# One block for the whole kernel, no loops in its first two layers, LSTM weights turned later by products with the identity, and split products with Wg0

## The chip, the cores and the metric

The kernel runs on one core of a Trainium2 chip. Its time is the device time of one execution in microseconds (us), as the median of the runs. The engines of a core are TensorE (PE, with its weight loads as PEld), VectorE (DVE), ScalarE (ACT), GpSimd (POOL) and SyncE (SP), each with a queue of its own that it works off in order. They meet by semaphores.

## The reference

Sixty-four graphs of 128 nodes with 128 features in f32 go through four residual layers, each closed by a layer norm. `_L0` to `_L3` are told here in short:

```python
def reference(x, adj, ...):
    x = _layernorm(x + _L0_gnn_ref(...))   # A_hat @ x, @ W1.T + b1, batchnorm over all 8192 rows, relu,
                                           # @ W2.T + b2, batchnorm over all rows
    x = _layernorm(x + _L1_gnn_ref(...))   # diag(adj) @ x @ W[0] + triu(adj) @ x @ W[1] + tril(adj) @ x @ W[2] + bias
    x = _layernorm(x + _L2_gnn_ref(...))   # h = relu(adj @ (x @ Wg0 + bg0)); h = relu(adj @ (h @ Wg1 + bg1))
                                           # then LSTMs over windows of 1, 2, 3 and 4 nodes
    x = _layernorm(x + _L3_gnn_ref(...))   # attention over 256 edges with 4 heads, softmax by source node
    return x
```

The two batch norms need the statistics of all rows before any row can go on. So the first layer falls into two passes over all tiles with a stop behind each.

## The kernel before

A tile is four graphs, 512 columns; there are 16 (NT). The order of the work is written out by hand: every stage of a pipeline has a delay, and in step u each engine issues its stages for tile u - delay in the order of the list. `pipeline` (line 40) writes out the first steps and puts the rest into a loop of the engine (`Fori`), `in_turns` (line 65) writes out all.

The program has four blocks. At the end of a block all engines meet.

- The first block (lines 395 to 489) loads the adjacency, W1, the vectors and the edges' indices, makes the identity, the normalised adjacency hatT and the turned W1.
- The second (lines 528 to 715) is the hidden layer. Per tile TensorE mixes four graphs with hatT (line 613), ScalarE casts the sum to its high half (652), VectorE makes the low half (699), TensorE multiplies with W1 in three passes of split f32 for each half of the 256 hidden columns (622 to 624), ScalarE adds b1 into HP (657), VectorE takes bn_stats (704). Between tiles TensorE turns the small weights (597 to 601) and the seven LSTM weight parts of 128x512 (605), by transposes. ScalarE makes a part's high half (646), VectorE its low half (683). SyncE loads x into two slots, and a part of the weights per tile. Then come the sort of the edges, and for each of the two column halves one aggregate, root and affine, in turn (`batchnorm`).
- The third (lines 725 to 798) is the second layer: relu on ScalarE (738), a product in plain f32 with W2 (753), b2 added by VectorE into XS (790), bn_stats (794), and at the end the picked rows and one more batch norm.
- The fourth (from line 1663) has all the rest. The convolution starts with norm_y (943, ScalarE), four transposes by TensorE (915), the sum z0 and its norm (978, VectorE), the normalised rows by GpSimd (880), the high half by ScalarE (949), the low half by GpSimd (887), the mix with the three parts of the adjacency in three passes (925 to 927), a copy by ScalarE (959) and the product with W3 (935). The graph layers follow at step 18: mix with adjT (1034), copy of the sum (1069), product with Wg0 in plain f32 (1041), B0 added (1090), relu (1073), product with Wg1 (1050), bg1 added (1097), mix with adjT (1060), relu and split (1077, 1102). Then the recurrence (from 1276), the attention and the output.

## Time and profile before

| | us |
|---|---|
| median of 3 runs (lowest, highest) | 668.14 (666.86, 668.46) |
| the profiled execution | 667.29 |
| its span, first to last instruction | 665.6 |
| TensorE busy, share of the span | 614.6 (92%) |
| VectorE | 507.6 (76%) |
| ScalarE | 473.6 (71%) |
| GpSimd | 248.2 (37%) |
| mean granted clock of TensorE | 0.971 |

### The profile page before, as it was taken

The numbers are of one execution on the slowest core, as the hardware profiler recorded it, in microseconds if no ns is written. First come the engines' busy times: TensorE is split into PE (matmuls) and PEld (weight loads), VectorE is DVE, ScalarE is ACT, GpSimd is POOL, SyncE is SP. The second block draws the span as 40 slices with busy tenths as digits, with TensorE's granted clock in tenths as the row PEclk, the third lists the DMA queues.
The fourth block names the chain that finished last, engine by engine and source line by source line (L and its number), as shares of the span: only waits on it lengthen the run. The fifth ranks groups of instructions, "written<-read, shape, count | busy, mean of one in ns | idle before, by whom it ended". The sixth has DMA issues, their size and how long they took to land.

```text
span 665.6 us, 11712 instructions
## 1 busy us (share of the span) xinstructions
PE 614.6 (92%) x3790; PEld 523.5 (79%) x3790; DVE 507.6 (76%) x1360; ACT 473.6 (71%) x869; POOL 248.2 (37%) x319
## 2 busy tenths in 40 slices
PE   6987958999999998989989999999997999899994
PEld 5974428999978886867768999997776888678894
DVE  3975875888755556879777888878698988748995
ACT  3875845899874458777876777666568999665765
POOL 4123307998920003344444333333265766300000
PEclk9998987999999998999989999999998899899998
DMA  5541001111000000000000000000000000001122
GB/s 145 164 132 32 0 16 49 55 58 49 2 1 1 1 1 1 0 0 0 0 1 1 0 1 1 1 0 1 1 0 1 2 6 5 11 7 56 55 74 80
DMA packets 32782, 16.90 MB, mean 25 GB/s; under 512 B 1964, under 2 KB 32728, under 8 KB 32728
## 3 DMA queue, kind: packets, MB, share of 16 engines
q1 hardware_dynamic: 31672, 15.69, 8.1%
q8 instruction: 29, 0.48, 0.3%
q10 hardware_dynamic: 1056, 0.52, 0.3%
q14 instruction: 25, 0.20, 0.1%
HBM read 11.76 MB, written 4.46 MB: 24 GB/s over the span
## 4 chain that ended last, share of the span: by engine, by line
PE 60%; DVE 13%; ACT 6%; issue 4%; POOL 2%; DMA 0%; DVEq 0%; ACTq 0%; SPq 0%; POOLq 0%
PE banks L1276 24%; PE banks L935 6%; PE banks L1586 3%; DVE G L1325 3%; PE banks L1468 2%; PE banks L1060 2%; DVE S_c L1347 2%; PE banks L1599 2%; PE banks L1041 2%; PE banks L1457 2%; PE banks L925 2%; PE banks L927 2%; PE banks L926 2%; PE banks L1050 2%; PE banks L1034 2%
## 5 line engine op out<-in xcount | busy, mean ns | idle before, releaser
L1286 ACT ACTIVATE G<-banks,lstm_b 128x512 f32<-128x512 f32 (+1 forms) x252 | 154.3, 635 | 55.4 <-PE banks L1276 44.6
L1276 PE MATMUL banks<-T_hi,WT_hi 128*128 128x512 f32 (+2 forms) x252 | 96.6, 383 | 12.8 <-POOL T_lo L1250 10.5
L1250 POOL TENSOR_TENSOR T_lo<-G,T_hi 128x512 f32 (+2 forms) x36 | 49.5, 1376 | 130.0 <-DVE T_hi L1328 130.0
L1276 PE MATMUL banks<-T_lo,WT_hi 128*128 128x512 f32 (+2 forms) x252 | 95.4, 378 | 0.0
L1276 PE MATMUL banks<-T_hi,WT_lo 128*128 128x512 f32 (+2 forms) x252 | 95.3, 378 | 0.0
L1253 POOL TENSOR_TENSOR S_lo<-G,S_hi 128x512 fp32r<-128x512 f32 (+1 forms) x36 | 46.1, 1281 | 75.9 <-DVE S_hi L1330 75.9
L1276 PEld LDWEIGHTS banks<-T_hi,WT_hi 128*128 128x128 f32 x252 | 48.3, 192 | 23.2 <-issue 9.9
L1325 DVE TENSOR_TENSOR G<-G 128x512 f32<-128x512 f32 (+1 forms) x72 | 47.1, 655 | 14.4 <-ACT G L1292 13.5
L143 DVE BATCH_NORM_STATS2 n_st<-z 128x6 f32<-128x128 f32 x256 | 55.9, 281 | 2.2
L1276 PEld LDWEIGHTS banks<-T_hi,WT_lo 128*128 128x128 f32 x252 | 48.4, 192 | 8.6
L1276 PEld LDWEIGHTS banks<-T_lo,WT_hi 128*128 128x128 f32 x252 | 48.4, 192 | 7.6
L1276 PE MATMUL banks<-S_hi,WT_hi 128*128 128x512 f32 (+1 forms) x144 | 52.2, 362 | 0.0
L1276 PE MATMUL banks<-S_hi,WT_lo 128*128 128x512 f32 (+1 forms) x144 | 52.1, 362 | 0.0
L1276 PE MATMUL banks<-S_lo,WT_hi 128*128 128x512 f32 (+1 forms) x144 | 51.9, 361 | 0.0
L1292 ACT ACTIVATE G<-S_c 128x512 f32<-128x512 f32 (+1 forms) x72 | 41.6, 578 | 13.7 <-DVE S_c L1347 13.3
L1347 DVE TENSOR_TENSOR S_c<-G 128x512 f32<-128x512 f32 (+1 forms) x36 | 45.0, 1249 | 3.8
L935 PE MATMUL banks<-W3s,mixed 128*128 128x128 f32 x384 | 45.7, 276 | 0.0
L935 PEld LDWEIGHTS banks<-W3s,mixed 128*128 128x128 f32 x384 | 44.6, 193 | 0.0
L959 ACT COPY mixed<-banks 128x384 f32<-128x384 f32 x64 | 30.7, 480 | 15.8 <-PE banks L927 13.9
L1358 DVE TENSOR_TENSOR S_c<-G 128x512 f32<-128x512 f32 (+1 forms) x36 | 26.9, 746 | 19.5 <-ACT G L1286 19.5
L1339 DVE TENSOR_TENSOR G<-G,S_c 128x512 f32<-128x512 f32 (+1 forms) x36 | 35.0, 971 | 8.1 <-ACT G L1286 7.2
L1411 POOL TENSOR_SCALAR XS<-z,n_rs,n_sh 128x128 f32<-128x128 f32 x64 | 27.8, 448 | 33.1 <-DVE n_sh L165 33.1
(232 smaller groups left out, 1578.0 us busy)
## 6 DMA issues: line engine op xcount, KB each, us to landing
xs_c<-in_x_dram SPq DMA_DIRECT2D x16, 256.0 KB, 2.7
out_dram<-os_ SPq DMA_DIRECT2D x16, 256.0 KB, 2.3
xs_a<-in_x_dram SPq DMA_DIRECT2D x14, 256.0 KB, 3.1
Wn<-in_L_gnn_Wih_dram SPq DMA_DIRECT2D x4, 256.0 KB, 3.4
score_rows<-sT SPq DMA_DIRECT2D x64, 4.0 KB
Wn<-in_L_gnn_Whh_dram SPq DMA_DIRECT2D x3, 256.0 KB, 2.7
xs_a<-in_x_dram ACTq DMA_DIRECT2D x2, 256.0 KB, 3.7
eT<-score_rows SPq DMA_DIRECT2D x2, 128.0 KB, 2.0
```

Of the source, the lines that this page charges most:

```text
L143: dve.bn_stats(self.st[:, s, b, :], z[:, b, :]).then_inc(self.stats_done, 1)
L935: ins = pe.matmul(pO[s][:, P * b:P * b + P], mixed[:, s, k, b, :], W3s[:, k, :], start=(k == 0), stop=(k == 2))
L959: act.copy(mixed[:, s, :, b, :], pMx[b][:, 0:3 * P].rearrange("p (k i) -> p k i", k=3)).then_inc(mixed_done, 1)
L1250: pool.tensor_tensor(ts.windows(H_lo), h.rearrange("p (w b) -> p w b", b=GB), ts.windows(H_hi).bitcast(F32), ALU.subtract).then_inc(lo_don ...
L1253: pool.tensor_tensor(cols(S_lo[:, ts.place, :], ts), h, cols(S_hi[:, ts.place, :], ts).bitcast(F32), ALU.subtract).then_inc(lo_done, 1)
L1276: ins = pe.matmul(cols(ts.banks[g], ts), w, h, start=(i == 0), stop=(i == len(parts) - 1))
L1286: act.activation(cols(G[:, ts.slot, g, :], ts), cols(ts.banks[g], ts), ACT.Tanh if g == G_ else ACT.Sigmoid, bias=lstm_b[:, 4 * ts.pi + g: ...
L1292: act.activation(cols(G[:, ts.slot, G_, :], ts), cols(S_c[:, ts.place, :], ts), ACT.Tanh).then_inc(tanh_done, 1)
L1325: dve.tensor_tensor(h, cols(G[:, ts.slot, O, :], ts), cols(G[:, ts.slot, G_, :], ts), ALU.mult).then_inc(h_done, 1)
L1339: dve.tensor_tensor(f_, f_, cell, ALU.mult).then_inc(fc_done, 1)
L1347: dve.tensor_tensor(cell, f_, i_, ALU.add).then_inc(cell_done, 1)
L1411: pool.tensor_scalar(XS[:, TB * t + b, :], z2[:, s, b, :], n2.rs[:, s, b:b + 1], n2.sh[:, s, b:b + 1], ALU.mult, ALU.add).then_inc(x3_done, 1)
```

## The change

All four blocks become one, and the engines no longer meet between them; semaphores carry each wait that is needed. `pipeline` is gone, and all stages are written out with `in_turns`. In particular:

- hatT is made ahead of W1's low half. x has four slots (X_SLOTS) in the hidden layer. The edges' indices are loaded behind x's fourth tile.
- The seven LSTM parts are loaded when the hidden layer has read its last x tile. TensorE turns them by products with the identity: three behind the second layer's last product, one at the convolution's step 0, two at step 1, one at step 2. ScalarE copies each whole to WT, and GpSimd splits them in the graph layers. The first gate product waits for that. The small weights are turned behind the last hidden tile, by transposes.
- bn_stats of the hidden layer comes one step earlier, and both halves' batch norm goes in one chain (`affine`).
- In the convolution the first three tiles are turned by products with the identity. The first tile's rows are normalised and split by VectorE, and mixed in two pairs (`first_mix`).
- The product with Wg0 is made of three passes of split f32. For that VectorE makes a low half of the mixed sum (`agg_low`), and the layers' later stages are one step later.

The diff, cut to its core:

```diff
+PARTS = 2 * SKIPS - 1
+X_SLOTS = 4
...
-def pipeline(eng, n, stages, straight=0):
...
-                    def lstm_weights(k):
-                        if k >= 2:
-                            sp.wait_ge(part_ps, k + 1)
-                        w = Wih[k:k + 1] if k < SKIPS else Whh[k - SKIPS + 1:k - SKIPS + 2]
-                        sp.dma_start(Wn[:, k, :, :], w.rearrange("p (g r) d -> r (p g) d", r=P)).then_inc(lw_in[k % 2], 16)
...
-                    def turn_weights(t, s, j, at):
-                        part = turned_at(t)
-                        if part is None:
-                            return
-                        if part >= 2:
...
-                    def lstm_high(t, s, j, at):
-                        part = turned_at(t)
-                        if part is not None and part >= 2:
-                            act.wait_ge(part_ps, part + 1)
-                            act.copy(WT_hi[:, part - 2, :], pLW[part % 2][:, :]).then_inc(lw_hi, 1)
...
+        def affine(dve, link, mv, aff, gamma, beta, aff_ok):
+
+            link(dve.reciprocal(aff[:, :, 1], aff[:, :, 0]))
+            link(dve.tensor_tensor(aff[:, :, 2], gamma, aff[:, :, 1], ALU.mult))
+            link(dve.tensor_tensor(aff[:, :, 1], mv[:, :, 0], aff[:, :, 2], ALU.mult))
+            dve.tensor_tensor(aff[:, :, 3], beta, aff[:, :, 1], ALU.subtract).then_inc(aff_ok, 1)
...
+                dve.tensor_scalar(hatT[:, :], pA[:, P:2 * P], deg[:, 5:6], None, ALU.mult).then_inc(hat_ok, 1)
+                dve.tensor_tensor(W1T_lo[:, :], pW[:, 0:2 * P], W1T_hi[:, :].bitcast(F32), ALU.subtract)
...
+            def loads(sp):
+                def load(t, s, j, at):
+                    if t >= X_SLOTS:
+                        sp.wait_ge(mix_done, t - X_SLOTS + 1)
+                    if t >= 2:
+                        load_x(sp, xs_a[:, t % X_SLOTS], x_in_a[t % X_SLOTS], t)
...
+                sp.wait_ge(mix_done, NT)
+                for k in range(PARTS):
+                    w = Wih[k:k + 1] if k < SKIPS else Whh[k - SKIPS + 1:k - SKIPS + 2]
+                    sp.dma_start(Wn[:, k, :, :], w.rearrange("p (g r) d -> r (p g) d", r=P)).then_inc(lw_in, 16)
...
+                def stats(t, s, j, at):
+                    for k in range(2):
+                        dve.wait_ge(hp_done, 2 * t + k + 1)
+                        dve.bn_stats(st1[:, k, t, :], HP[:, k, ds(t * TC, TC)]).then_inc(stat_done, 1)
+                in_turns(NT, [(0, low), (1, stats), (0, vectors), (0, count_lower)])
+                dve.wait_ge(stat_done, 2 * NT)
+                for k in range(2):
+                    dve.bn_aggr(mv1[:, k, :], st1[:, k, :, :]).then_inc(var_done, 1)
+                dve.wait_ge(root_done, 1)
+                affine(dve, link, mv1, aff1, vec[:, V_G1:V_G1 + 2], vec[:, V_BE1:V_BE1 + 2], aff1_ok)
+                dve.wait_ge(turned_ps, 1)
...
+                def turn_weights(part):
+                    if part >= 5:
+                        pe.wait_ge(weights_sb, part - 1)
+                    for g in range(4):
+                        ins = pe.matmul(pTurn[part][:, P * g:P * g + P], Wn[:, part, g, :], ident[:, :], start=True, stop=True)
+                    ins.then_inc(weights_ps, 1)
...
+                def turn_others(t, s, j, at):
+                    if t < 3:
+                        for part in ((3,), (4, 5), (6,))[t]:
+                            turn_weights(part)
...
+                def take(part):
+                    act.wait_ge(weights_ps, part + 1)
+                    act.copy(WT[:, part, :], pTurn[part][:, :]).then_inc(weights_sb, 1)
+                act.wait_ge(picked_ps, 1)
+                act.copy(picked_rows[:, :, :], pPick[:, 0:EC * P].rearrange("p (c n) -> p c n", c=EC)).then_inc(picked_sb, 1)
+                for part in range(AT_ONCE - 1):
+                    take(part)
+                act.wait_ge(var_done, 1)
+                act.activation(aff2[:, 0:1], mv2[:, 1:2], ACT.Sqrt, bias=eps[:, 0:1]).then_inc(root_done, 1)
+                take(AT_ONCE - 1)
+
+                def take_before(t, s, j, at):
+                    if t == 0:
+                        take(3)
+
+                def take_after(t, s, j, at):
+                    if t == 0:
+                        take(4)
+                    if t == 1:
+                        take(5)
+                        take(6)
+                return [(1, take_before)], [(1, take_after)]
...
                         pe.wait_ge(z0_done, 1)
                     for b in range(TB):
-                        ins = pe.transpose(pTr[:, P * b:P * b + P], yT[:, s, P * b:P * b + P], ident[:, :])
+                        rows, to = yT[:, s, P * b:P * b + P], pTr[:, P * b:P * b + P]
+                        ins = pe.matmul(to, rows, ident[:, :], start=True, stop=True) if t < 3 else pe.transpose(to, rows, ident[:, :])
                     ins.then_inc(tr_done, 1)
 
+                def first_mix(t, s, j, at):
+                    if t == 0:
+                        pe.wait_ge(weights_sb, 3)
+                        pe.wait_ge(picked_sb, 1)
+                        pe.wait_ge(first_lo, 1)
+                        mix_rows(t, s, range(2))
+                        pe.wait_ge(lo_done, 1)
+                        mix_rows(t, s, range(2, TB))
+
                 def mix(t, s, j, at):
-                    pe.wait_ge(lo_done, t + 1)
-                    for b in range(TB):
+                    if t:
+                        pe.wait_ge(lo_done, t + 1)
+                        mix_rows(t, s, range(TB))
+
+                def mix_rows(t, s, rows):
+                    for b in rows:
                         if late(t):
                             pe.wait_ge(mixed_done, TB * t + b - 3)
...
+                return [(4, product), (3, mix), (2, first_mix), (0, turn)]
 
...
+                def first_high(t, s, j, at):
+                    if t == 0:
+                        act.wait_ge(x1_done, 2)
+                        act.copy(x1_hi[:, s, 0:2, :], x1[:, s, 0:2, :]).then_inc(first_hi, 1)
+                        act.wait_ge(x1_done, TB)
+                        act.copy(x1_hi[:, s, 2:TB, :], x1[:, s, 2:TB, :]).then_inc(hi_done, 1)
+
...
+                def first_rows(t, s, j, at):
+                    if t == 0:
+                        dve.wait_ge(n0.sh_done, 1)
+                        for b in range(TB):
+                            dve.tensor_scalar(x1[:, s, b, :], z0[:, s, b, :], n0.rs[:, s, b:b + 1], n0.sh[:, s, b:b + 1],
+                                              ALU.mult, ALU.add).then_inc(x1_done, 1)
+                        for q, (ready, done) in enumerate(((first_hi, first_lo), (hi_done, lo_done))):
+                            half = slice(2 * q, 2 * q + 2)
+                            dve.wait_ge(ready, 1)
+                            dve.tensor_tensor(x1_lo[:, s, half, :], x1[:, s, half, :], x1_hi[:, s, half, :].bitcast(F32),
+                                              ALU.subtract).then_inc(done, 1)
...
+                def split(t, s, j, at):
+                    if t < PARTS:
+                        if t == 0:
+                            pool.wait_ge(weights_sb, PARTS)
+                        pool.tensor_copy(WT_hi[:, t, :], WT[:, t, :]).then_inc(high_chain, 1)
+                        pool.wait_ge(high_chain, t + 1)
+                        pool.tensor_tensor(WT_lo[:, t, :], WT[:, t, :], WT_hi[:, t, :].bitcast(F32), ALU.subtract).then_inc(lw_split, 1)
...
+                    pe.wait_ge(agl_done, t + 1)
                     if late(t):
                         pe.wait_ge(h1p_done, t - 1)
-                    pe.matmul(pH1[s][:, :], Wg0s[:, :], ag[:, s, :], start=True, stop=True).then_inc(g0_done, 1)
+                    pe.matmul(pH1[s][:, :], Wg0_hi[:, :], ag_hi[:, s, :], start=True, stop=False)
+                    pe.matmul(pH1[s][:, :], Wg0_lo[:, :], ag_hi[:, s, :], start=False, stop=False)
+                    pe.matmul(pH1[s][:, :], Wg0_hi[:, :], ag_lo[:, s, :], start=False, stop=True).then_inc(g0_done, 1)
...
-                return [(0, mix1), (3, prod2), (1, prod1), (4, mix2)]
+                return [(0, mix1), (4, prod2), (2, prod1), (5, mix2)]
...
+                def agg_low(t, s, j, at):
+                    dve.wait_ge(ag_done, t + 1)
+                    dve.tensor_tensor(ag_lo[:, s, :], pAg[s][:, :], ag_hi[:, s, :].bitcast(F32), ALU.subtract).then_inc(agl_done, 1)
...
                 def visit(ts, prev):
+                    if isinstance(ts.n, int) and ts.n == 0:
+                        pe.wait_ge(lw_split, PARTS)
...
-                in_turns(NT, conv + after(LAYERS_AT, layers))
+                in_turns(NT, conv + turn_others + after(LAYERS_AT, layers))
...
+                layers, conv = after(LAYERS_AT, layers_act(act)), conv_act(act)
+                in_turns(NT, layers + conv[:-2] + take_before + conv[-2:-1] + take_after + conv[-1:])
...
```

On TensorE, at the start of the hidden layer, this stood before (pLW is the bank for turned weights, pMix that of the mixed tile, pHid that of the hidden tile):

```order
L597 MATMUL pLW<-ident,W2n 128x128 x2
L597 MATMUL pLW<-ident,Wlin_n 128x128
L597 MATMUL pLW<-ident,Wval_n 128x128
L622 MATMUL pHid<-agg_hi,W1T_hi 128x512
L623 MATMUL pHid<-agg_lo,W1T_hi 128x512
L624 MATMUL pHid<-agg_hi,W1T_lo 128x512
L622 MATMUL pHid<-agg_hi,W1T_hi 128x512
L623 MATMUL pHid<-agg_lo,W1T_hi 128x512
L624 MATMUL pHid<-agg_hi,W1T_lo 128x512
L613 MATMUL pMix<-hatT,xs_a 128x128 x4
L599 MATMUL pLW<-ident,Wout_n 128x128
L601 MATMUL pLW<-adjT,ones 128x128
```

And now (all banks have one name):

```order
L608 MATMUL banks<-hatT,xs_a 128x128 x8
L619 MATMUL banks<-agg_hi,W1T_hi 128x512
L620 MATMUL banks<-agg_lo,W1T_hi 128x512
L621 MATMUL banks<-agg_hi,W1T_lo 128x512
L619 MATMUL banks<-agg_hi,W1T_hi 128x512
L620 MATMUL banks<-agg_lo,W1T_hi 128x512
L621 MATMUL banks<-agg_hi,W1T_lo 128x512
L608 MATMUL banks<-hatT,xs_a 128x128 x4
```

The turns of W2, Wlin, Wval and Wout and the product with ones have left the place between the first tiles.

On ScalarE, from the picked rows and the second root to the copies of the mixed rows (n_sd is a layer norm's root, L959 the copy), before:

```order
L742 COPY picked_rows<-pPick 128x256
L744 ACTIVATE aff<-mv,eps 128x1
L725 UNCONDITIONAL_BRANCH
L1703 UNCONDITIONAL_BRANCH
L943 ACTIVATE yT_c<-XS,aff 128x512 x2
L153 ACTIVATE n_sd<-n_mv,eps 128x4
L943 ACTIVATE yT_c<-XS,aff 128x512
L949 CAST x_hi<-x 128x512
L153 ACTIVATE n_sd<-n_mv,eps 128x4
L943 ACTIVATE yT_c<-XS,aff 128x512
L959 COPY mixed<-banks 128x3x128 x4
L949 CAST x_hi<-x 128x512
```

Now, from behind the second root (WT is a copied weight part, L968 and L970 are the first tile's two high halves, L988 is the copy of the mixed rows):

```order
L963 ACTIVATE yT_c<-XS,aff 128x512 x2
L788 COPY WT<-banks 128x512
L130 ACTIVATE n_sd<-n_mv,eps 128x4
L788 COPY WT<-banks 128x512
L968 CAST x_hi<-x 128x256
L970 CAST x_hi<-x 128x256
L963 ACTIVATE yT_c<-XS,aff 128x512
L130 ACTIVATE n_sd<-n_mv,eps 128x4
L788 COPY WT<-banks 128x512 x2
L963 ACTIVATE yT_c<-XS,aff 128x512
L988 COPY mixed<-banks 128x3x128 x4
L978 CAST x_hi<-x 128x512
```

Four weight parts stand between the convolution's first activations and the first tile's copy of mixed rows, two of them behind the second root of the layer norm; the second tile's high half (L978) comes behind that copy.

On TensorE, one step of the graph layers, before:

```order
L1060 MATMUL banks<-adjT,gs 128x128 x4
L1034 MATMUL banks<-adjT,XS 128x128 x4
L1050 MATMUL banks<-Wg1s,h 128x128 x4
L1041 MATMUL banks<-ag,Wg0s 128x512
L1060 MATMUL banks<-adjT,gs 128x128 x4
L1034 MATMUL banks<-adjT,XS 128x128 x4
```

And now:

```order
L1113 MATMUL banks<-adjT,gs 128x128 x4
L1085 MATMUL banks<-adjT,XS 128x128 x4
L1103 MATMUL banks<-Wg1s,h 128x128 x4
L1092 MATMUL banks<-ag_hi,Wg_hi 128x512
L1093 MATMUL banks<-ag_hi,Wg_lo 128x512
L1094 MATMUL banks<-ag_lo,Wg_hi 128x512
L1113 MATMUL banks<-adjT,gs 128x128 x4
```

The product with Wg0 is three records in place of one, with the same work before and behind it.

## Rows read from the trace of the kernel before

**Rows 1.** Timeline, hidden layer: start us, us, engine line operation, output<-input, count [idle before].

```profile
7.64 3.75 PE L613 MATMUL pMix<-hatT,xs_a 128*128 128x128 f32 x16 [0.64 <-PEq L403]
...
11.51 0.69 PE L597 MATMUL pLW<-ident,W2n 128*128 128x128 f32 x2
...
17.78 0.59 ACT L652 CAST agg_hi<-pMix 128x512 fp32r<-128x512 f32 x1 [0.20 <-PE pMix L613]
...
18.97 1.05 PE L613 MATMUL pMix<-hatT,xs_a 128*128 128x128 f32 x8
...
19.86 0.60 PE L605 MATMUL pLW<-ident,Wn 128*128 128x128 f32 x4
...
46.95 0.69 DVE L699 TENSOR_TENSOR agg_lo<-pMix,agg_hi 128x512 fp32r<-128x512 f32 x1 [0.72 <-ACT agg_hi L652]
...
48.61 0.59 ACT L652 CAST agg_hi<-pMix 128x512 fp32r<-128x512 f32 x1 [0.20 <-PE pMix L613]
...
50.89 0.59 ACT L652 CAST agg_hi<-pMix 128x512 fp32r<-128x512 f32 x1 [0.20 <-PE pMix L613]
```

**Rows 2.** Waits, 14 to 56 us: who for whom, us in total, times, longest.

```profile
PEld pMix L613 <- DMA xs_a<-in_x_dram: 3.1, 3, 1.8
```

**Rows 3.** Timeline, from the first stage's end to the second layer.

```profile
52.12 3.65 DVE L704 BATCH_NORM_STATS2 st<-HP 128x6 f32<-128x512 f32 x6
...
55.80 0.59 DVE L494 BATCH_NORM_AGGREGATE mv<-st 128x2 f32<-128x96 f32 x1
...
59.72 0.16 DVE L500 TENSOR_TENSOR aff<-vec,aff 128x1 f32<-128x1 f32 x1
...
60.41 2.22 ACT L738 ACTIVATE hr<-HP,aff 128x512 f32<-128x512 f32 x3 [1.31 <-PEq L528]
...
61.28 1.22 PE L753 MATMUL pOut_b<-hr,W2T 128*128 128x512 f32 x1 [4.84 <-ACT hr L738]
```

**Rows 4.** Busy time by window: width, PE, PEld, DVE, ACT, POOL, granted clock, DMA, GB/s.

```profile
61.20:64.50 3.30, 3.22 (x4) 1.46 (x5) 0.00 (x0) 2.14 (x4) 3.22 (x5) 0.55 0.53 159
95.00:108.50 13.50, 8.62 (x31) 7.38 (x32) 6.51 (x36) 5.92 (x13) 6.32 (x12) 0.50 0.21 60
259.00:260.00 1.00, 1.00 (x4) 0.81 (x3) 0.97 (x3) 0.69 (x2) 0.36 (x1) 0.50 0.00 0
```

**Rows 5.** Timeline, second layer and the convolution's first activation.

```profile
87.15 0.75 DVE L790 TENSOR_SCALAR XS<-pOut_b,vec 128x512 f32 x1
...
88.87 0.75 DVE L790 TENSOR_SCALAR XS<-pOut_b,vec 128x512 f32 x1
...
90.27 0.61 PE L759 MATMUL pPick<-A_sb,srcT 128*128 128x128 f32 x4
...
92.10 0.59 DVE L494 BATCH_NORM_AGGREGATE mv<-st 128x2 f32<-128x96 f32 x1
92.78 0.29 ACT L744 ACTIVATE aff<-mv,eps 128x1 f32<-128x1 f32 x1 [1.49 <-DVEq L495]
...
94.35 1.52 ACT L943 ACTIVATE yT_c<-XS,aff 128x512 f32<-128x512 f32 x2 [1.28 <-PEq L725]
```

**Rows 6.** Timeline, first and third tile's first mix in the convolution.

```profile
103.17 0.69 PE L925 MATMUL banks<-splitT_hi,x_hi 128*128 128x384 f32 x1 [2.13 <-POOL x_lo L887]
...
116.11 0.42 PE L925 MATMUL banks<-splitT_hi,x_hi 128*128 128x384 f32 x1
```

**Rows 7.** Chain that ended last, graph layers: start us, us, what.

```profile
202.14 0.86 PE banks L1041 x2
203.00 0.89 PE banks L1060 x8
...
206.54 0.89 PE banks L1060 x8
```

**Rows 8.** Timeline, TensorE: first gate product, and one after an idle stretch.

```profile
246.63 0.48 PE L1276 MATMUL banks<-T_hi,WT_hi 128*128 128x512 f32 x1
...
258.21 0.50 PE L1276 MATMUL banks<-T_hi,WT_hi 128*128 x1 [2.95 <-POOL T_lo L1250]
```

More of the change, by code:

```diff
@@ L24 @@
 SKIPS = 4
-STEPS = 4
+PARTS = 2 * SKIPS - 1
+X_SLOTS = 4
 GROUPS = 4
@@ L287, in adj_resnorm_kernel @@
     with Scope(nc) as top:
-        sb = top.sb
+        sb, sem = top.sb, top.sem
+        all_banks = top.ps("banks", [P, 8 * TC])
+        BANK = [all_banks[:, TC * i:TC * i + TC] for i in range(8)]
         eps = sb("eps", [P, 1])
```

771 lines of the change are left out of this document (375 added, 396 removed).

## The prediction

> **What bounds the kernel now.** I read the timeline first, since the change touches only the start, and there asked for each stage which engine's next instruction never waits; then the stretches between stages, where TensorE is idle; then the granted clock there; last the chain of waits in the graph layers.
>
> In the first stage (hidden layer) the cast of the mixed tile comes at 48.61 and 50.89, a period of 2.28 us [rows 1]. TensorE fills it: four f32 products with hatT (eight records) from 18.97 to 19.86, 0.89 us, which leaves 1.39 for six split passes, 0.23 each. But from the cast of 17.78 to that of 50.89 pass 33.11 us for twelve tiles, where 12 x 2.28 is 27.36. The other 5.75 us are seven turned LSTM parts in TensorE's queue and late x tiles (3.1 us of waits for them, [rows 2]).
>
> Between the stages TensorE stands: bn_stats ends at 52.12 + 3.65 = 55.77, two chains of variance, root and affine follow one behind the other (the first aggregate at 55.80, the last small operation at 59.72), relu starts at 60.41, and the first product of the second layer at 61.28 [rows 3]. There the granted clock is 0.55 in the first 3.3 us [rows 4]. The second layer then runs at 1.72 us per tile (87.15 to 88.87), which TensorE sets; its last product ends at about 90.3, where the pick begins, and the next block's first activation comes at 94.35 [rows 5]. From 95 to 108.5 the clock is 0.50 [rows 4], and the first tile goes the long way over GpSimd, so that the first mix starts at 103.17 and the third at 116.11 [rows 6]. From there TensorE has no gap in the convolution. The graph layers have a period of 3.54 us (203.00 to 206.54), also TensorE's, 0.86 of it the product with Wg0 [rows 7]. The recurrence and the rest are not touched.
>
> **The change, part by part.** I write every sum as the shift of an event against before.
>
> *Start, -1.4.* hatT is made ahead of W1T_lo and there is no block border, so the first mix starts at about 7.0, not 7.64 (-0.6) [rows 1]. The W2, Wlin, Wval turns at 11.51 (0.7) and W_out's with its neighbour (0.35, my estimate from half of the former) go out of the queue, with some 0.1 of waiting. That is -1.8. The first sixteen records take 3.75 us, where eight take 0.89 later [rows 1], so the clock is still low at their end, and more of the first hidden tile may now run at half speed: +0.4 of its 1.4.
>
> *First stage, -5.75.* No LSTM part is turned, loaded or split there, x has four slots in place of two and its loads have no 256 KB weight loads beside them. So I take the bare period for all tiles. What hides the loads is a lead of three tiles, 6.8 us. Cover gone, it costs at most the 3.1 us of [rows 2]. The rank on VectorE (once, 0.7 us) has a tile of slack. Sum -7.15.
>
> *Affine, -2.55.* bn_stats comes one step earlier, so 0.4 goes at the end. Both columns share one chain: two aggregates of 0.59, one root of 0.29 with hand-overs, four small operations (0.8 from the root's end at 93.07 to 94.35 [rows 5] without the border), and no border (0.5, from 59.88 to 60.41): 2.5 us from the last bn_stats to relu, where 60.41 - 55.77 is 4.64 [rows 3]: -2.15. Meanwhile TensorE turns the small weights too, beside the sorting of the edges as before, so its idle time before the second layer falls to about 1 us. Sum -9.7.
>
> *Clock in the second layer, -1.5.* From 61.28 to 90.27 are 29.0 us, 16 x 1.72 is 27.5. With so short an idle time I expect the full clock. If it drops still, the 1.5 are lost. The copies of the edges on ScalarE (0.75) and of small weights on VectorE (0.4 and 0.6) stand in queues with 0.2 and 0.3 us of free time per tile, but each has about 0.9 us of slack by the two banks. Sum -11.2.
>
> *Turn of the weights and start of the convolution, +0.2.* ScalarE now has the picked rows and two copies of 128x512 (0.59 each, the duration of the cast in [rows 1]) ahead of the second root. The second of them waits for eight identity products and is done at about last product + 2.85, while the aggregate at 92.10 let the root go at 92.78, 2.3 behind [rows 5]: +0.65. The border between the small operations and 94.35 gives 0.4 back. Sum -11.0: the first activation of the convolution at 83.35.
>
> *First tile, -1.0.* Before, from the first activation: first mix +8.8, third mix +21.8 [rows 5, 6]. Now VectorE does the rows and both halves of the split in pairs. The bounds of its four 128x128 operations, which no row shows, are 0.5 and 1.4 us (one bn_stats of 128x512, as many elements and read only, takes 0.61 [rows 3]); I take 0.8. Then the first mix starts at about +6. But this gain of 2.8 is mostly not passed on. ScalarE's queue has two more weight copies (1.2 us) behind the second tile's root and ahead of the fourth tile's activation and of the copies of the mixed rows: these start at about +11.5, and the second tile's high half comes behind them, so GpSimd's low half and the second mix come at +15.5 by my count and the third at +20.8, where it was +21.8. Bounds: 0 (ScalarE later by 1 us) and -2.8. The second order excerpt shows this queue. Sum -12.0. The product with the identity takes 1.05 for four (eight records) against 0.60 for four transposes at full clock [rows 1], +0.45 for each of seven parts and three tiles; they lie where TensorE would wait for ScalarE.
>
> *Graph layers, -2.5.* The product with Wg0 is three split passes at 0.23, 0.70, instead of 0.86 [rows 1, 7]: 16 x 0.16 = 2.5. VectorE gets one more operation like the 0.69 of [rows 1] per tile, the fourth, 2.8 in all, of a period of 3.38; each stage now has one more step between it and what it waits for, so I cost this at nothing. If its queue should set the pace, the 2.5 go. The head and tail of the layers gain a step, filled with other tiles' products. GpSimd splits the seven parts where it was idle, in fourteen operations that have some 45 us until the first gate product: nothing.
>
> Sum: -1.4 - 5.75 - 2.55 - 1.5 + 0.2 - 1.0 - 2.5 = -14.5. The profiled execution of before is 667.29 us with a span of 665.6, so it gives 652.8; the median of the runs is 668.14, and with it I forecast 653.6.
>
> **Clock and transposes.** Row first: from 95 to 108.5, with three tiles turned by transposes and idle stretches between, the clock stays at 0.50, the level of 1.2 GHz [rows 4]. One idle stretch of 2.95 us, at 258.21 [rows 8], was followed by 0.50 at 259 [rows 4]. Behind the change the longest idle stretch there is about 2.3 us, between the last identity product and the first activation's end.
> The Trainium skill (TensorE: Matmul & The Clock Gate, PE-mode transpose) states that the full clock does not engage for transpose-mode, which does not count as busy in the same way; by it a product with the identity does count, and the full clock would be kept. The trace agrees as far as it goes (0.50 over those 13.5 us), but idle time explains it as well. By the rule the sum stands; without it, the next rival holds.
>
> **The rivals.** *The clock falls at the turn to the convolution.* For it: 2.3 us of idle time is near the 2.95 that sufficed. Against: the stretch is filled with products on both sides. Then first mix (2.1 us more at half clock), the turns and the first product run as before: some 3.5 us, 657.1.
>
> *Less is gained because another engine takes over in the first stage or the layers.* VectorE is busy 1.9 of 2.28 us per tile in the first stage (0.69 and two bn_stats of 0.61 [rows 1, 3]), with bn_stats now a step earlier and so ahead of the next low half; in the layers 2.8 of 3.38. Against: in both I find each wait met in time, by 0.05 us in the first stage. Price: 0.1 per tile in the first stage and the 2.5 of the layers, 4 us: 657.6.
>
> *More is gained.* If the first mix at +6 is passed on in full (-1.8), and the start loses nothing to the low clock (-0.4), it is 651.4. For it: only the estimate of ScalarE's order stands against.
>
> *Slower than before.* The clock, once at 0.50 at the turn to the convolution, stays there much longer than the 13.5 us of before, since ScalarE's weight copies hold TensorE up between its bursts. Each us at half clock in this stage, where TensorE sets the pace, loses half a us, so from 29 us of it beyond before's the gain is gone; at 40 us more the time is 653.6 + 20 = 673.6. Against: before, with more idle time, the clock came back at 108.5 and stayed.
>
> **How the numbers follow.** Forecast 0.60; clock falls 0.17; another engine 0.10; more gained 0.09; slower 0.03; 0.01 that it comes out within 0.3% (2 us, about what a measurement can tell from no change). The range 650.0 to 658.5 takes in the three middle rivals. Faster 0.96, same 0.01, slower 0.03.
>
> **What would show it.** A period of 2.28 us from the fourth cast to the sixteenth with no wait for x; relu at about 50.7; clock 1.00 in the second layer's first 3 us, its first product at 51.5; first activation at 83.35; first mix about 6 us behind it and the third about 20.8; copies of weights on ScalarE between them; a period of 3.38 in the layers; the first gate product at about 232, not 246.63 [rows 8]. It is wrong if that last event is not 13 to 16 us earlier, or if anything behind it takes another time than before.

## The result, and the profile of the changed kernel

The changed kernel takes 652.14 us (median of four executions, 651.78 to 654.48) where the kernel before takes 668.3 (four, 666.86 to 669.37). The ratio is 0.9767, 95% interval 0.9737 to 0.9797: faster, by 16.2 us of the medians. The forecast was 653.6 with a range of 650.0 to 658.5. The profiled execution is the slowest of the four, 654.48 with a span of 651.6; the other three have spans of 649.6 to 649.8. So its trace is 14.0 us shorter than that of before (665.6), and about 2 us of the gain have to be looked for in what differs between executions of one kernel. A second set of runs ("again" below) gives 0.9787 (0.9744 to 0.983), 15.0 us of the medians: the gain is there each time, but whether it is more than 2% is not settled by the second one alone.

From the page: busy time of TensorE and the chain that ended last.

```profile
span 651.6 us, 11703 instructions
...
PE 611.2 (94%) x3846; PEld 527.3 (81%) x3846; DVE 516.8 (79%) x1371; ACT 475.0 (73%) x869; POOL 258.4 (40%) x330
...
PE 73%; DVE 13%; ACT 7%; issue 4%; POOL 1%; DMA 1%; DVEq 0%; ACTq 0%; SPq 0%; POOLq 0%
```

TensorE's instructions now make up 73% of the chain. The timeline of the changed kernel from the first product to the second layer, columns as in [rows 1]:

```profile
6.84 3.79 PE L608 MATMUL banks<-hatT,xs_a 128*128 128x128 f32 x16
...
16.03 0.59 ACT L648 CAST agg_hi<-banks 128x512 fp32r<-128x512 f32 x1 [0.20 <-PE banks L608]
...
43.47 0.59 ACT L648 CAST agg_hi<-banks 128x512 fp32r<-128x512 f32 x1 [0.20 <-PE banks L608]
...
46.55 1.40 DVE L680 BATCH_NORM_STATS2 st<-HP 128x6 f32<-128x512 f32 x2 [0.28 <-ACT HP L653]
...
47.98 1.03 DVE L684 BATCH_NORM_AGGREGATE mv<-st 128x2 f32<-128x96 f32 x2
...
49.05 0.30 ACT L657 ACTIVATE aff<-mv,eps 128x2 f32<-128x2 f32 x1 [1.83 <-DVE mv L684]
...
50.18 2.22 ACT L776 ACTIVATE hr<-HP,aff 128x512 f32<-128x512 f32 x3 [0.83 <-DVE aff L451]
...
51.14 1.10 PE L741 MATMUL banks<-hr,W2T 128*128 128x512 f32 x2 [1.30 <-ACT hr L776]
```

The fourth cast is at 16.03 (17.78 before) and the sixteenth at 43.47 (50.89): twelve tiles take 27.44 us, 2.287 each. One chain of small operations leads from the statistics' end at 47.95 to relu at 50.18, 2.23 us where it was 4.64. TensorE waits 1.30 before the second layer.

The turn to the convolution, on TensorE and ScalarE:

```profile
78.68 0.61 PE L754 MATMUL banks<-A_sb,srcT 128*128 128x128 f32 x4
...
82.70 1.52 ACT L963 ACTIVATE yT_c<-XS,aff 128x512 f32<-128x512 f32 x2
...
89.32 0.41 PE L937 MATMUL banks<-splitT_hi,x_hi 128*128 128x384 f32 x1 [0.75 <-DVE x_lo L1025]
...
92.40 1.06 PE L749 MATMUL banks<-ident,Wn 128*128 128x128 f32 x8
93.50 0.58 ACT L788 COPY WT<-banks 128x512 f32<-128x512 f32 x1 [1.07 <-PE banks L749]
...
94.69 1.61 ACT L988 COPY mixed<-banks 128x384 f32<-128x384 f32 x4
...
98.23 0.44 PE L937 MATMUL banks<-splitT_hi,x_hi 128*128 128x384 f32 x1
...
103.49 0.45 PE L937 MATMUL banks<-splitT_hi,x_hi 128*128 128x384 f32 x1
```

From the convolution's first activation (82.70) it is 6.6 us to the first mix, 12.0 to the copies of the mixed rows, 15.5 to the second mix and 20.8 to the third. In the table by window (columns as in [rows 4]) both stretches that were at 0.55 and 0.50 before have the full clock:

```profile
51.10:54.40 3.30, 3.26 (x8) 1.61 (x9) 1.23 (x2) 3.27 (x5) 0.00 (x0) 1.00 0.59 167
82.70:96.20 13.50, 10.46 (x80) 9.94 (x81) 8.46 (x42) 7.99 (x17) 3.03 (x5) 1.00 0.20 59
```

In the graph layers the chain shows a period of 3.38 (186.89 to 190.27), with three passes of 0.23 in place of the 0.86 of [rows 7], and the first gate product comes at 231.19, where it was 246.63 [rows 8]:

```profile
186.20 0.23 PE banks L1092
186.43 0.23 PE banks L1093
186.66 0.23 PE banks L1094
186.89 0.89 PE banks L1113 x8
...
190.27 0.89 PE banks L1113 x8
```
```profile
231.19 0.48 PE L1335 MATMUL banks<-T_hi,WT_hi 128*128 128x512 f32 x1
```

That is a shift of -15.44 us. But at the span's end it is -14.0: between the first gate product and the end about 1.5 us are given back, in code that the change does not touch.

### The profile page after: what moved, and what is told of

Read it like the earlier page. It is cut to its first block, busy times and chain, and to the rows that moved or that the text cites. A ratio compares the mean times of both kernels' runs of the same rounds, so it can differ in the third digit from the quotient of the medians.

```text
span 651.6 us, 11703 instructions
## 1 busy us (share of the span) xinstructions
PE 611.2 (94%) x3846; PEld 527.3 (81%) x3846; DVE 516.8 (79%) x1371; ACT 475.0 (73%) x869; POOL 258.4 (40%) x330
## 4 chain that ended last, share of the span: by engine, by line
PE 73%; DVE 13%; ACT 7%; issue 4%; POOL 1%; DMA 1%; DVEq 0%; ACTq 0%; SPq 0%; POOLq 0%
PE banks L1335 25%; PE banks L952 7%; PE banks L741 4%; PE banks L1645 3%; DVE G L1384 3%; PE banks L608 2%; PE banks L1527 2%; PE banks L1113 2%; DVE S_c L1406 2%; PE banks L1516 2%; PE banks L1658 2%; PE banks L1103 2%; PE banks L1085 2%; PE banks L937 2%; PE banks L939 2%
## 5 line engine op out<-in xcount | busy, mean ns | idle before, releaser
L1406 DVE TENSOR_TENSOR S_c<-G 128x512 f32<-128x512 f32 (+1 forms) x36 | 43.7, 1215 | 4.5 <-DVE G L1403 0.9
L1417 DVE TENSOR_TENSOR S_c<-G 128x512 f32<-128x512 f32 (+1 forms) x36 | 26.6, 740 | 19.2 <-ACT G L1345 19.2
L988 ACT COPY mixed<-banks 128x384 f32<-128x384 f32 x64 | 30.4, 480 | 11.4 <-PE banks L939 9.6
```

The costliest lines, as they stand in the source:

```text
L988: act.copy(mixed[:, s, :, b, :], pMx[b][:, 0:3 * P].rearrange("p (k i) -> p k i", k=3)).then_inc(mixed_done, 1)
L1406: dve.tensor_tensor(cell, f_, i_, ALU.add).then_inc(cell_done, 1)
```

## The experiments

Each kernel is the changed one with one edit more. I use four distances, since they don't hold the variation of what lies before or behind them: A, from the pick to the convolution's first activation; B, from there to the first copy of mixed rows; C, from there to the third mix; D, from the pick to the first gate product. E, from the first gate product to the last activation, is code that no kernel here touches. All in us, each from one profiled execution; the time is the median of all executions, and their number stands behind it. E runs to the start of the last group of activations. The ratio is to executions of the kernel before that ran beside that kernel: their medians were 671.52, 667.02 and 668.66 in the three later sets, so times of different sets are not to be subtracted. The edits ran in these sets: all transposed, first tile by GpSimd, one f32 product and two slots (671.52); weights transposed, turns in the first stage, again, and all transposed with the last part later (667.02); the others (668.66).

| kernel | time (n) | ratio to before, 95% | A | B | C | D | E |
|---|---|---|---|---|---|---|---|
| before | 668.3 (4) | 1 | 4.08 | 10.2 | 21.8 | 156.4 | 414.5 |
| changed | 652.14 (4) | 0.9767 (0.9737-0.9797) | 4.02 | 12.0 | 20.8 | 152.5 | 416.0 |
| changed, again | 652.03 (4) | 0.9787 (0.9744-0.983) | 4.03 | 12.0 | 20.8 | 152.7 | 412.1 |
| all transposed | 649.5 (4) | 0.9702 (0.9643-0.9761) | 3.45 | 10.6 | 19.3 | 150.6 | 413.8 |
| weights transposed | 651.06 (1) | | 3.45 | 12.1 | 20.9 | 152.3 | 413.3 |
| tiles transposed | 649.22 (4) | 0.9698 (0.9648-0.9748) | 4.02 | 11.0 | 19.8 | 151.7 | 417.0 |
| weights transposed, three parts twice | 656.7 (1) | | 3.98 | 11.5 | 20.3 | 152.2 | 417.1 |
| first tile by GpSimd | 656.14 (4) | 0.9817 (0.9753-0.9881) | 4.02 | 14.3 | 23.1 | 155.1 | 412.1 |
| one f32 product | 656.22 (4) | 0.9803 (0.9735-0.9871) | 4.02 | 12.0 | 20.8 | 154.9 | 413.9 |
| two slots | 654.15 (4) | 0.9781 (0.9718-0.9845) | 4.02 | 12.0 | 20.8 | 152.8 | 412.1 |
| turns in the first stage | 656.42 (1) | | 4.03 | 12.0 | 20.8 | 152.6 | 416.1 |
| two slots and loads | 652.89 (1) | | 4.02 | 12.0 | 20.8 | 152.8 | 413.0 |
| tiles transposed, last part later | 649.82 (4) | 0.9713 (0.9664-0.9761) | 4.03 | 9.8 | 18.7 | 150.4 | 414.3 |
| all transposed, last part later | 648.66 (6) | 0.9724 (0.9691-0.9756) | 3.45 | 9.8 | 18.6 | 149.8 | 416.1 |

A to D repeat within 0.3 us where the code in them is the same. The times alone would not have told these edits apart: E alone spreads over 5 us. No kernel here puts a block's end, a loop or the two chains of the batch norm back, so what those parts of the change are worth is read from distances alone.

### Transposes in place of products with the identity

```
-  pe.matmul(pTurn[part][:, P * g:P * g + P], Wn[:, part, g, :], ident[:, :], start=True, stop=True)
+  pe.transpose(pTurn[part][:, P * g:P * g + P], Wn[:, part, g, :], ident[:, :])
...
-  ins = pe.matmul(to, rows, ident[:, :], start=True, stop=True) if t < 3 else pe.transpose(to, rows, ident[:, :])
+  ins = pe.transpose(to, rows, ident[:, :])
```

> The changed kernel, but the seven weight parts and the first three tiles are turned by transposes instead of products with the identity. Theory 1 (transposes do not hold the clock): the granted clock falls to 0.50 at the turn to the convolution, as in the kernel before, and stays there for several us; the first activation of the convolution (82.70) comes 0.3 to 0.8 us later, the first mix (89.32) some 2 us later, the first gate product (231.19) 3 to 3.5 us later, time about 655.5. Theory 2 (idle time decided the clock, not the kind of product): the clock stays at 1.00, the first mix comes within 0.3 us of 89.32 or earlier, since four transposes take 0.6 where four products with the identity take about 1; first gate product within 0.5 us of 231.19, time 652.

The clock did fall once, but to no lasting effect, and the first mix came not 2 us later but 6.1 us behind the first activation, against 6.6. D is 1.9 us shorter. So neither theory held as written: theory 1 missed the time, theory 2 missed the fall. TensorE in this kernel, then its window:

```profile
79.31 1.47 PE L749 MATMUL banks<-ident,Wn 128*128 128x128 f32 x12
...
83.18 0.66 PE L914 MATMUL banks<-ident,yT_c 128*128 128x128 f32 x4 [2.39 <-ACT yT_c L963]
```
```profile
84.00:88.00 4.00, 3.07 (x15) 2.46 (x13) 3.49 (x18) 1.94 (x5) 0.00 (x0) 0.57 0.22 66
```

Three parts are turned in 1.47 us by 12 records, where 24 records take 2.84. A is 0.57 shorter for it, and 2.39 us of idle time follow in place of 1.60. Which of the two, the kind of product or the idle time, brought the clock down needed the next runs.

> The changed kernel, only the seven weight parts turned by transposes; the first three tiles still by products with the identity. Theory 1 (ScalarE's copies wait for the turned parts, so 0.45 us more for each part turned by identity products delays the copies of the mixed rows): nearly the whole gain of the run with both transposed: pick to first activation of the convolution 3.45 (4.02 in the changed kernel), first copy of mixed rows 10.5 to 11 behind that activation (12.0 there), third mix 19.4 to 19.8 (20.8 there). Theory 2 (the turn of the first tiles, which the layer norm's chain waits for, carries it): first activation 3.45 behind the pick, but the third mix still at 20.3 or more.

A is 3.45 as theory 1 says, C is not: 20.9, as theory 2 says. The clock is again 0.50 within 84 to 88 us, and TensorE is busy for nearly all of the window, where with everything transposed it was busy for 3.07 us of it:

```profile
84.00:88.00 4.00, 3.92 (x22) 3.55 (x21) 2.49 (x14) 1.18 (x3) 0.00 (x0) 0.57 0.22 66
```

> The changed kernel, only the first three tiles turned by transposes; the weight parts by products with the identity. The clock was 0.50 for some 3.4 us just behind the turn (from 84 or 85 us) in the three runs whose weight parts were transposed, and 1.00 there in the six others. Theory 1 (the weight parts' transposes bring the clock down there): 1.00 at 82 to 96 us; pick to first activation 4.02, third mix 19.8 to 20.4 behind that activation (20.8 in the changed kernel), time 651. Theory 2 (any transposes there do): 0.50 behind the turn, third mix at 21 or more.

Theory 1: the clock stays at 1.00, and C falls by 1.0 us to 19.8. The time is lower than 651, at 649.22, but its executions lie 6 us apart (647.64 to 653.8).

To part idle time from transposes, the first three weight parts were turned twice by transposes, so that TensorE works as long as in the changed kernel:

```
-  for g in range(4):
+  for g in list(range(4)) * 2 if part < AT_ONCE else range(4):
```

> The changed kernel with weight parts and, unlike it, each of the first three parts turned twice by transposes, so that TensorE works as long as with products with the identity (2.9 us) and then waits as short (1.6 us, against 2.4 with single transposes). First tiles by products with the identity. Theory 1 (transposes themselves bring the clock down): 0.50 from 84 or 85 us on, as in the three runs. Theory 2 (the idle time of 2.4 us does): 1.00 there.

```profile
80.06 2.78 PE L749 MATMUL banks<-ident,Wn 128*128 128x128 f32 x24
...
84.47 1.16 PE L914 MATMUL banks<-ident,yT_c 128*128 128x128 f32 x8 [1.62 <-ACT yT_c L963]
```
```profile
84.00:88.00 4.00, 3.04 (x25) 2.83 (x26) 1.94 (x10) 1.93 (x4) 0.00 (x0) 1.00 0.09 26
```

Transposes for 2.78 us, then 1.62 us idle: the clock is 1.00, theory 2. With this run, none of the ten profiled executions whose idle time there is 1.6 us shows a fall, and all three with 2.39 us do. But the doubled transposes are the only one of these runs that has transposed weight parts and the short idle time together, and it is one execution. In the second layer the same idle time of 1.30 us is followed by a fall in some executions and not in others (below). So the run speaks against transposes as the cause, and doesn't prove idle time.

Its C of 20.3 beside 20.9 with single transposes puts the price of the fall at 0.6 us, about what the shorter turn gains in A; without the fall the transposed weight parts gain 0.5 in C as well (20.3 against 20.8). With everything transposed the fall seems to cost nothing: the first mix comes at 6.11 us with it, and at 6.12 without it (tiles transposed). There TensorE had idle time in that stretch (3.07 us busy of 4.00), with the first tiles turned by products it had nearly none (3.92).

### The first tile by GpSimd again

```
-  if t == 0: return          (apply0 and low on GpSimd)
+  apply0(0), low(0) on GpSimd at step 1; first_rows on VectorE left out
-  act.copy(x1_hi[:, s, 0:2, :], ...), act.copy(x1_hi[:, s, 2:TB, :], ...)
+  act.copy(x1_hi[:, s, :, :], x1[:, s, :, :]).then_inc(hi_done, 1)
```

> The changed kernel, but the first tile's rows and low half are made by GpSimd in one piece again and the high half by ScalarE in one piece. Theory 1 (the prediction: ScalarE's weight copies hold up the copies of the mixed rows, so an early first mix is hardly passed on): first mix 2.5 to 3.5 us later than 89.32, third mix (103.49) at most 1.3 us later, first gate product within 1.3 us of 231.19, time 652.1 to 653.4. Theory 2 (it is passed on): third mix and first gate product 2.5 us or more later, time 655.

Theory 2 in kind, with a size a little under its 2.5: the first mix comes 8.9 us behind the first activation (6.6 in the changed kernel, +2.3), B is 2.3 longer, C is 2.3 longer, D 2.6. Here is why ScalarE's queue did not hide it:

```profile
90.01 1.27 POOL L872 TENSOR_TENSOR x_lo<-x,x_hi 128x512 fp32r<-128x512 f32 x1 [0.73 <-ACT x_hi L969]
...
91.42 0.41 PE L938 MATMUL banks<-splitT_hi,x_hi 128*128 128x384 f32 x1 [3.07 <-ACT WT L788]
...
95.56 0.59 ACT L788 COPY WT<-banks 128x512 f32<-128x512 f32 x1 [4.26 <-PE banks L749]
```

The first mix needs GpSimd's low half, which ends at 91.28; that the row names a copy of ScalarE, ended 0.02 us later, is the profile's guess among several waits. ScalarE then waits 4.26 us for the turned seventh part. That turn stands behind the first mix in TensorE's queue, so whatever delays the first mix delays the copy of that part, and with it all that stands behind on ScalarE. In the changed kernel the same wait is still 1.07 (its row at 93.50 above).

### The last part's copy later

```
   def take_after(t, ...): if t == 1: take(5)
-                                     take(6)
+  def take_last(t, ...): if t == 0: take(6)      (delay 3, behind copy_mixed and high)
```

> First three tiles turned by transposes, weight parts by products with the identity, and ScalarE's copy of the seventh part behind the first tile's copies of the mixed rows. Theory 1 (ScalarE waits 1.07 us for the seventh part ahead of these copies, and 0.6 for the copy itself): first copy of mixed rows about 10 us and third mix 18.3 to 19 behind the first activation, clock 1.00 there, time 650. Theory 2 (something else paces them): third mix within 0.5 us of the run with transposed tiles alone.

> The changed kernel with weight parts and first tiles turned by transposes and ScalarE's copy of the seventh part moved behind the first tile's copies of the mixed rows. Theory 1 (ScalarE's queue holds these copies up): first copy of mixed rows about 9.9 us and third mix about 18.7 behind the convolution's first activation (10.55 and 19.34 in the run with transposes alone), time about 649. Theory 2 (the second tile's layer norm or the turned fourth tile sets the pace there): the same as with transposes alone, third mix at 19.3, time 649.5.

Theory 1 for both on the distances. With transposed tiles, B goes from 11.0 to 9.8 and C from 19.8 to 18.7; with all transposed, C from 19.3 to 18.6. ScalarE in the second kernel, with the seventh part's copy now behind the mixed rows and no wait:

```profile
93.09 1.60 ACT L991 COPY mixed<-banks 128x384 f32<-128x384 f32 x4
...
95.27 0.60 ACT L788 COPY WT<-banks 128x512 f32<-128x512 f32 x1
```

With all transposed D is 149.8, 2.7 us less than in the changed kernel. Its median is 648.66 (six executions, 647.31 to 651.91), where the changed kernel, on the same chip in the same run, has 652.03 (651.16 to 654.35): 3.4 us less, though the two intervals of the ratio overlap. It has the shortest D of this study; by time and ratio it can't be told from the other kernels with transposed tiles (ratios 0.9698 to 0.9713).

### The first stage: turned parts, slots and loads

```
+  if 3 <= t < 10: 4 x pe.transpose(BANK[7][...], ident, ident)      behind mix and hidden
```

> The changed kernel with four transposes of the identity, whose result nobody reads, put behind each of the tiles 3 to 9 of the hidden layer, as the seven weight parts stood in TensorE's queue before. Theory 1 (TensorE fills the period, and these turns took most of the 5.75 us): the sixteenth cast of the mixed tile comes 3.5 to 4.5 us later relative to the fourth than in the changed kernel (27.44 us between them there). Theory 2 (the period hides them in gaps, and the rest around the parts, their copies on the other engines and their loads, took the time): under 1 us later.

From the fourth to the sixteenth cast it is 30.58 us (15.79 to 46.37), 3.14 more than 27.44, or 0.45 for each group. That is a little less than the 3.5 of theory 1, and far from theory 2. Only TensorE's share is put back here, not the copies of the parts on ScalarE and VectorE.

```
-  X_SLOTS = 4
+  X_SLOTS = 2
```

> The changed kernel with two slots for the x tiles in place of four. Theory 1 (the missing weight loads, not the slots, removed the waits for x): the sixteenth cast of the mixed tile (43.47) comes within 0.7 us, time 652.5. Theory 2 (the lead of the loads removed them): waits for x of about 3 us return, sixteenth cast at about 46.5, time 655.

Theory 1: the sixteenth cast is at 43.32, the twelve tiles take 27.76 us, 0.3 more, and the largest wait for x is 0.5 us, before the first product.

```
   X_SLOTS = 2, and beside the x tiles at tiles 2, 3, 5, 6, 7, 8, 9:
+  sp.dma_start(XS[:, 4 * k:4 * k + 4, :], w...).then_inc(beside_in, 16)
```

> The changed kernel with two slots for x, and with the seven weight parts loaded beside the x tiles at tiles 2, 3 and 5 to 9 of the hidden layer (into room that is free then; nothing reads them), as in the kernel before. Theory 1 (these loads made the waits for x, which cost the part of the 5.75 us that the turned parts in TensorE's queue, 3.1 by their own run, did not): waits for x of 2 to 3 us return and the fourth to the sixteenth cast take 2 to 3 us more than the 27.76 of the run with two slots. Theory 2 (the rest of the stage's order took it): waits under 0.7 us, under 0.7 us more.

29.72 us, 1.96 more than with two slots alone, and the waits for x are back (columns as in [rows 2]):

```profile
PEld banks L614 <- DMA xs_a<-in_x_dram: 2.8, 3, 1.3
```

Theory 1, at the edge of its size. The turned parts (3.1) and the loads (2.0) together make 5.1 of the 5.67 us that the twelve tiles gained. What the other 0.5 is was not tried, and neither were four slots with the loads beside them.

### The product with Wg0

```
-  three passes: Wg0_hi x ag_hi, Wg0_lo x ag_hi, Wg0_hi x ag_lo
+  pe.matmul(pH1[s][:, :], Wg0s[:, :], ag_hi[:, s, :].bitcast(F32), start=True, stop=True)
```

> The changed kernel, but the product with Wg0 is one f32 product again, with the rounded half of the tile alone (the low half is still made and waited for, but left out of the product). Theory 1 (TensorE sets the pace of the layers): period of the layers 3.37 to 3.54, first gate product 2.5 to 2.8 us later than 231.19, time 654.8. Theory 2 (the gain of the layers comes from their new order, not from the three passes): period within 0.05 of 3.37, time 652.

The period is 3.54 again (187.48 to 191.02 between two such products, and 0.86 for one in the chain), D is 2.4 us longer. Theory 1, just under its range of 2.5 to 2.8. From the first product of the layers to the first gate product it is 61.03 us, 58.74 in the changed kernel and 61.51 before: 2.3 us come from the three passes, and 0.5 from something else in the layers that stays, which was not looked for.

### The changed kernel once more

> The changed kernel unchanged, run again. Theory 1 (where the granted clock falls differs between executions, and the 1.4 us given back at about 508 us was such a fall): the time between the first gate product and the last activation is 412 to 414.5 and not 416.0, or if it is 416, again with a stretch at 0.50 behind the idle time of 1.87 us at the second attention product; the stretches at 0.50 lie at other places than 244, 329, 490, 507 and 554. Theory 2 (the order of the changed kernel costs it): 416 again, clock 1.00 at that place.

E is 412.1, not 416.0, in the same kernel: theory 1. The same product with the same idle time ahead of it, first in the profiled execution of the changed kernel, then in this one, each with its window:

```profile
506.64 0.39 PE L1501 MATMUL banks<-WQV_hi,WT_hi 128*128 128x256 f32 x1 [1.87 <-DVE WT_lo L1590]
```
```profile
507.50:510.00 2.50, 2.50 (x14) 2.50 (x13) 1.77 (x11) 1.65 (x4) 1.56 (x2) 0.50 0.03 7
```
```profile
505.81 0.39 PE L1501 MATMUL banks<-WQV_hi,WT_hi 128*128 128x256 f32 x1 [1.86 <-DVE WT_lo L1590]
```
```profile
506.50:510.00 3.50, 3.50 (x41) 3.07 (x39) 3.42 (x15) 3.32 (x7) 2.48 (x5) 1.00 0.02 5
```

In one execution the clock falls there to 0.50, in the other it does not. Behind the first gate product the changed kernel shows it at 0.50 at 244, 329, 490, 507 and 554 us, and again only at 488 and 553 (in every run one more begins at 644 to 650, near the end). Over all runs E follows the number and place of these stretches: the three with those last two alone and nothing between them ("again", the first tile by GpSimd, two slots) have 412.1, 412.1 and 412.1, and the three with the five places of the changed kernel ("changed", turns in the first stage, all transposed with the last part later) have 416.0, 416.1 and 416.1. In the two with 417.0 and 417.1 the first of the five is twice as long (6.8 us). The kernel before has five in its E of 414.5, but one of them, at 518 to 522 us, lies where TensorE had to wait anyway: its idle time behind it is 0.27 us, where the changed kernel has 1.87 at the same product.

```profile
521.99 0.39 PE L1442 MATMUL banks<-WQV_hi,WT_hi 128*128 128x256 f32 x1 [0.27 <-DVE WT_lo L1531]
```

That is the place where the changed kernel's profiled execution loses its lead: the shift is -15.35 at this product (521.99 to 506.64), and -13.85 behind it, when its clock is back (533.09 to 519.24 for the same later product in the two chains): 1.5 us.

## Why the prediction was right, and where it was not

The time and its sign were right, and so were most of the mechanisms. The two errors that matter lie in one part of the sum, where they offset each other in part. Up to the first gate product the profiled execution gains 15.4 us where the sum has 14.5: start, affine, turn of the weights and layers each gave 0.3 more than forecast.

- *Start, -1.4.* Measured -1.75 at the fourth cast. The +0.4 for the first hidden tile at the low clock was lost, and a little more: its six passes, up to the next mix, take 2.32 us (1.80 before, 1.49 for the next tile). The first mix comes 0.8 earlier, not 0.6, and the sixteen mixes up to the first hidden pass or turn take 0.4 less (3.48 against 3.87), which the sum did not have. The term varies with the execution: in unchanged code the six passes take 1.50 to 2.58 us, and over the twelve other runs the fourth cast lies between 15.27 and 16.91. The changed kernel, then before:

```profile
10.32 0.79 PE L619 MATMUL banks<-agg_hi,W1T_hi 128*128 128x512 f32 x1
...
12.64 1.05 PE L608 MATMUL banks<-hatT,xs_a 128*128 128x128 f32 x8
```
```profile
12.28 0.78 PE L622 MATMUL pHid<-agg_hi,W1T_hi 128*128 128x512 f32 x1
...
14.08 1.05 PE L613 MATMUL pMix<-hatT,xs_a 128*128 128x128 f32 x8
```

- *First stage, -5.75.* Measured -5.67, with no wait for x. The two causes named are the right ones and make 3.1 and 2.0 of it. The four slots, named as what hides the loads, are worth 0.3 us once the weight loads are gone: what removed the waits for x is those loads' absence.
- *Affine, -2.55.* Measured -2.81. Two aggregates take 1.03 together, not twice 0.59, and the chain from the statistics to relu 2.23 instead of 2.5. How much of it is the common chain and how much the missing block border, no run parts.
- *Clock in the second layer, -1.5.* Measured -1.36 from relu to the pick. This term is no property of the kernel: "again" has 0.57 in that stretch (51.1 to 54.4), with the same idle time of 1.30. Of the thirteen profiled executions of kernels with the change, five show the fall there. The forecast took the likelier case and should have carried the other one inside the range by name; the range did hold it.
- *Turn of the weights, +0.2.* Measured -0.06 (first activation 82.70). The net of 0.65 for ScalarE's second weight copy and 0.4 for the border was 0.26 too large.
- *First tile, -1.0.* Measured -0.97, which looks exact and is luck. The step that failed is "this gain of 2.8 is mostly not passed on". The first mix on VectorE is worth 2.3 us and all of it is passed on (first tile by GpSimd). C is 23.1 there and 21.8 before, so 1.3 us are taken back, though the clock is now full. What takes them is shown in part: transposed tiles and the later copy of the seventh part together bring C from 20.8 to 18.7, so the products with the identity and the weight parts in the queues of TensorE and ScalarE cost more than these 1.3. I had counted ScalarE's queue as if it ran by itself; it waits for the turn of the seventh part, and that stands behind the first mix on TensorE. The count by hand of 11.5, 15.5 and 20.8 (measured 12.0, 15.5 and 20.8) hit because it was made for the kernel as it is; what the kernel would do without the edit was not counted at all.
- *Products with the identity at no cost.* The second step that failed: "they lie where TensorE would wait for ScalarE". They cost 1.0 us in C for the three tiles, and for the weights 0.57 in A and 0.5 in C; with both as transposes D is 1.9 us shorter, a fall of the clock included.
- *Graph layers, -2.5.* Measured -2.77 from the layers' first product to the first gate product, the product with Wg0 2.3 to 2.4 of it.
- *Behind the first gate product, nothing.* In the profiled execution +1.5. The prediction said that it would be wrong if anything behind took another time than before. Something did, and the runs show that it is where the clock fell in that execution. The other three spans, 2 us shorter, agree with it, but nothing on record shows where their clock fell.

Of the rivals, "the clock falls at the turn to the convolution" did not come true in the changed kernel, and the runs with single transposes show that its price was too high: I gave 3.5 us, and a fall there costs 0.6 or less. "Slower" had no support: in the kernels with the change no stretch at the low clock ahead of the last one is longer than 6.8 us, where before had one of 13.5. "More is gained" named the right mechanism, the first mix passed on in full, but its price of 1.8 on top was wrong, as the gain was already in the count.

The Trainium skill (TensorE: Matmul & The Clock Gate, PE-mode transpose) states that the full clock does not engage for transpose-mode, which does not count as busy in the same way. No run here bears it out, and where page and runs differ the runs decide: during 24 transposes in 2.78 us and behind them the granted clock is 1.00, and with the first three tiles transposed it is 1.00 from 82 to 96 us, though products stand between the transposes there.

What went with the fall at the turn was idle time of 2.39 us against 1.6, in three executions against ten. Idle time could explain the stretch of 13.5 us in [rows 4] as well (4.34 us idle ahead of it), as the prediction allowed; that it does was not shown, since no run restored before's idle stretches:

```profile
95.22 1.11 PE L915 MATMUL banks<-ident,yT_c 128*128 128x128 f32 x4 [4.34 <-ACT yT_c L943]
```

## What to carry over

Count the kernel as it would be without the edit with the same care as the kernel with it: a sum can come out exact with the gain put down to the wrong edit, and only the undone edit shows it. Where two queues hand work to each other (a turn behind a mix on TensorE, its copy ahead of the mixed rows on ScalarE), follow the waits both ways before calling either the bound; the better order can then be a small edit. And where a clock falls or not from one execution to the next, judge small edits by distances between events that the edit touches, and don't read a shift far behind it as its doing.

## What was not expected of the hardware

The same code with the same idle time of 1.87 us ahead of it ran at the full clock in one execution and at half in another, and so did the second layer behind 1.30 us. With the number and place of such falls, the time of the untouched code went from 412.1 to 417.1 us. A fall costs next to nothing where TensorE waits for another engine anyway (518 us before, where 1.6 of the 1.87 us of idle time took it up), up to 0.6 us at the turn to the convolution, and 1.5 us in the attention. Four transposes of 128x128 f32 take 0.44 us from one group to the next, where four products with the identity take 0.89, and the granted clock was no higher for the latter.
